# Statistics of the last two blocks and the key sums at other places in TensorE's order, one q group behind the first projection

## The diff under test

`stats(6)` stands one group of v later, `stats(7)` stands half a subtile of k and v plus the context earlier, `ksums` and `qproj(7, 1)` change places, the groups q(5, 5) and q(6, 1) stand later, and the numbering and ScalarE's evictions follow. No operation is added or left out.

```diff
@@ gq, gkv
     if i == 5:
-        return (120, 121, 122, 123, 140, 157, 182, 183)[j]
-    return 184 + j if i == 6 else 174 + j
+        return (120, 121, 122, 123, 140, 181, 182, 183)[j]
+    return 184 + j if i == 6 else 173 + j
...
-    return (124, 141, 158)[i - 5] + 4 * s + jt
+    return (124, 141, 157)[i - 5] + 4 * s + jt
@@ tensor_program
-                else:
-                    qproj(5, i - 2)
+                elif i == 6:
+                    qproj(5, 4)
                 for s in range(NSUB):
                     kvproj(i, s, 0, 2)
+                    if i == 6 and s == 1:
+                        stats(7)
+                    kvproj(i, s, 2, 3)
                     if i == 5 and s == 1:
                         stats(6)
-                    kvproj(i, s, 2, 4)
+                    kvproj(i, s, 3, 4)
                     context(NSUB * i + s - 1)
-                    if i < 5 and s == 0 or i == 6 and s == 1:
+                    if i < 5 and s == 0:
                         stats(i + 1)
             qproj(7, 0)
             context(NT - 1)
+            qproj(7, 1)
             ksums()
-            qproj(7, 1)
...
             qproj(7, 6)
             qproj(7, 7)
+            qproj(5, 5)
             qproj(5, 6)
             qproj(5, 7)
             qproj(6, 0)
-            qproj(6, 1)
             proj(0)
-            for j in range(2, 5):
+            for j in range(1, 4):
                 qproj(6, j)
             stats2(0)
-            for j in range(5, CK):
+            for j in range(4, CK):
                 qproj(6, j)
@@ scalar_program
-                        if i == 5 and s == 1 and jt == 1:
+                        if i == 5 and s == 1 and jt == 2:
                             rows(6)
-                    if i < 5 and s == 0 or i == 6 and s == 1:
+                        if i == 6 and s == 1 and jt == 1:
+                            rows(7)
+                    if i < 5 and s == 0:
                         rows(i + 1)
```

More of the change, by code:

```diff
@@ L708, in scalar_program @@
                         square(6, j)
[L709 to L713, removed]
+                elif i == 6:
+                    evict_q(5, 4)
+                    square(7, 5)
+                    square(7, 6)
                 for s in range(NSUB):
@@ L743, in scalar_program @@
             evict_q(7, 7)
+            evict_q(5, 5)
             evict_q(5, 6)
@@ L746, in scalar_program @@
             evict_q(6, 0)
-            evict_q(6, 1)
             for j in range(CK):
                 square2(0, j)
-            for j in range(2, 5):
+            for j in range(1, 4):
                 evict_q(6, j)
             rows2(0)
-            for j in range(5, CK):
+            for j in range(4, CK):
                 evict_q(6, j)
```

## The computation

```python
qkv = layernorm(x) @ w_qkv.T               # x: 8 x 4096 x 1024
q, k = relu(q), relu(k)                    # 16 heads of 64
ksum = k.sum(axis=-1)                      # over the 64 entries of a head
z = 1.0 / (einsum('bhd,bhdn->bhn', ksum, q) + eps)
context = einsum('bhdn,bhen->bhde', v, k)
x = x + (einsum('bhde,bhen->bhdn', context, q) * z) @ w_proj.T + b_proj
x = x + relu(layernorm(x) @ w1 + b1) @ w2 + b2     # 1024 -> 4096 -> 1024
```

## Where the time went without the edit

| What | Value |
|---|---|
| median of 3 runs | 1404.67 us (1403.49 to 1404.75) |
| the profiled execution's own time | 1404.98 us |
| its span, slowest core (core 5) | 1403.9 us |
| spans of the 8 cores | 1398.6 to 1403.9 us |
| TensorE matmul busy | 1375.7 us, 98% |
| VectorE busy | 619.9 us, 44% |
| ScalarE busy | 413.2 us, 29% |
| GpSimd busy | 249.7 us, 18% |

### One profiled run, no edit

One profiled execution on the slowest core, in us unless ns is written; L12 is line 12 of the kernel. 1 busy time (PEld: TensorE's weight loads), 2 busy tenths in 40 slices (PEclk: granted clock), 3 DMA queues, 4 the chain that ended last, 5 costly groups with the idle time before them and its releaser, 6 DMA issues.

```text
span 1403.9 us, 18738 instructions; the slowest of 8 cores (1398.6 to 1403.9 us)
## 1 busy us (share of the span) xinstructions
PE 1375.7 (98%) x6536; PEld 628.0 (45%) x6536; DVE 619.9 (44%) x923; ACT 413.2 (29%) x658; POOL 249.7 (18%) x188
## 2 busy tenths in 40 slices
PE   5999999999999999999999999999999999999999
PEld 1444444444444444444444444444444444444444
DVE  4356657572563443453334345433524443452122
ACT  3444444442532221222222113222221321222211
POOL 2032221222050121022003202200320220032000
PEclk8999999999999999999999999999999999999999
DMA  9956334501799003001200300020030003001001
GB/s 188 198 95 120 66 77 100 106 1 61 112 188 195 1 1 151 1 0 61 90 1 1 150 1 1 39 113 1 0 148 3 1 15 136 0 1 60 0 1 60
DMA packets 18155, 89.32 MB, mean 64 GB/s; under 512 B 2304, under 2 KB 2320, under 8 KB 12944
## 3 DMA queue, kind: packets, MB, share of 16 engines
q0 software_dynamic: 4704, 31.48, 13.7%
q1 hardware_dynamic: 13360, 56.63, 11.9%
HBM read 92.30 MB, written 25.17 MB: 84 GB/s over the span
## 4 chain that ended last, share of the span: by engine, by line
PE 94%; DMA 2%; DVE 2%; issue 1%; ACT 0%; POOL 0%; SPq 0%; DVEq 0%; ACTq 0%; POOLq 0%
PE PB L482 32%; PE PB L469 31%; PE PB L367 14%; PE PB L433 8%; PE PB L353 4%; PE PB L337 2%; PE PB L376 1%; DMA m_sb<-m_raw 1%; DMA x1f<-xb 1%; DMA wq_sb<-wq 1%; DVE lnx L848 0%; PE PB L454 0%; SPq L1165 0%; PE PB L406 0%; POOL kacc L1056 0%
## 5 line engine op out<-in xcount | busy, mean ns | idle before, releaser
L482 PE MATMUL PB<-h,w 128*128 128x512 bf16 x2048 | 449.8, 379 | 0.0
L469 PE MATMUL PB<-ln,w_sb 128*128 128x512 bf16 x2016 | 440.3, 379 | 0.3 <-ACT h L672 0.3
L672 ACT ACTIVATE h<-PB,b1c_sb 128x512 bf16<-128x512 f32 x256 | 175.6, 687 | 555.3 <-PE PB L469 547.2
L482 PEld LDWEIGHTS PB<-h,w 128*128 128x128 bf16 x2048 | 200.3, 98 | 242.0 <-issue 1.8
L469 PEld LDWEIGHTS PB<-ln,w_sb 128*128 128x128 bf16 x2016 | 197.2, 98 | 238.4 <-issue 0.7
L970 DVE TENSOR_TENSOR x1b<-x1b,PB 128x512 f32<-128x512 f32 x96 | 66.0, 687 | 133.9 <-PE PB L482 133.8
L367 PE MATMUL PB<-wk_sb,lnx 128*128 128x512 bf16 x512 | 116.9, 383 | 2.2 <-DVE lnx L848 2.2
L367 PE MATMUL PB<-wv_sb,lnx 128*128 128x512 bf16 x512 | 115.6, 379 | 0.0
L433 PE MATMUL PB<-qz,m_sb 128*128 128x512 bf16 x512 | 111.8, 379 | 1.4 <-DMA m_sb<-m_raw 1.4
L970 DVE TENSOR_TENSOR x1a<-x1a,PB 128x512 f32<-128x512 f32 x96 | 66.0, 687 | 90.2 <-PE PB L482 90.2
L1056 POOL TENSOR_TENSOR kacc<-kacc,kt 128x1024 f32<-128x1024 f32 x31 | 68.4, 2207 | 209.5 <-ACT kt L621 209.2
(11 more groups left out here) (126 smaller groups left out, 908.8 us busy)
## 6 DMA issues: line engine op xcount, KB each, us to landing
w_sb<-w POOLq DMA_DIRECT2D x8, 1024.0 KB, 19.2
qz<-qsc SPq DMA_DIRECT2D x8, 1024.0 KB, 9.9
w<-w POOLq DMA_DIRECT2D x4, 2048.0 KB, 26.5
x1b<-xb SPq DMA_DIRECT2D x4, 2048.0 KB, 8.1
outb<-x1a SPq DMA_DIRECT2D x16, 512.0 KB, 3.1
outb<-x1b SPq DMA_DIRECT2D x15, 512.0 KB, 2.7
xa<-xb POOLq DMA_DIRECT2D x6, 1024.0 KB, 9.9
x1a<-xb SPq DMA_DIRECT2D x3, 2048.0 KB, 8.1
```

What stands on the lines that cost most here:

```text
L469: mm = T.matmul(PB[n % 2][:, :], w1_sb[:, w // 4, c, (w % 4) * 128:(w % 4 + 1) * 128], ln2[:, c, :], start=(c == 0), stop=(c == CK - 1))
L482: mm = T.matmul(PB[2 + m % 2][:, :], w2_sb[k][:, wl, d * 128:(d + 1) * 128], h[:, wl, :], start=(wl == 0), stop=(wl == QW - 1))
L672: A.activation(h[:, wl, :], PB[bank][:, :], AF.Relu, bias=b1c[:, QW * k + wl:QW * k + wl + 1]).then_inc(s_hev, 1)
```

## A guess before measuring

TensorE was taken as busy nearly throughout, so only its gaps between 260 and 420 us could be won: mainly 3.0 to 4.0 at lnx and 1.2 to 1.7 before the feed-forward part, summed to 5 us of 1404.67, or 1399.7 (1397.5 to 1402.2).

## Measured

Change in run time: -0.27%.

The kernel after takes 1401.4 us (median of ten runs) against 1404.58 us before (1403.31 to 1408.0). The ratio is 0.9973, with a 95% interval of 0.9962 to 0.9984: faster by 0.27%, or 3.8 us by the ratio, 2.2 to 5.3 by its interval.

A forecast was written before the change was run, and what follows sets the result against it.

The forecast's parts named there:

- block 6's statistics stop waiting, block 7's begin to wait about 1.3 us; the two cancel: TensorE at both statistics: one v group put ahead covers block 6's 1.23 us wait; block 7's gains about 1.3.
- the gap at lnx of block 7: TensorE before block 7's k groups: 2.18 us idle plus about 1.7 of slow matmuls, 4.0 together; 3.0 to 4.0 won.
- the moved group fills the wait at the second normalization: Four q groups instead of three before the feed-forward part fill TensorE's wait of 1.33 us and some tenths; 1.2 to 1.7 won.
- the key sums stop waiting, but the folds behind them wait: Behind q(7, 1) the key sums lose their 0.51 us wait, but folds wait for the copied sums; 0.1 is left.
- the wait for the folded matrix stays: TensorE's wait for the folded matrix is unchanged, as six groups still cover it.
- the sum is 5 us, 1399.7: Whole kernel: 5 us won of 1404.67, giving 1399.7 us; the slowest core may win less, as cores differ in these gaps.
- The slower side: GpSimd's key sums delay VectorE's block 7 sums, TensorE idles over 2 us; about 1407.5 us; chance of slower 0.02.

## Review

### Why the prediction was right

**Main cause.** Block 7's statistics stood too late, so that TensorE idled 2.18 us for its normalized block, `lnx`. Put half a subtile earlier, alone, they took that wait away and brought the time from 1404.47 to 1401.91 us. The stretch of TensorE around the change (from the context product ahead of block 6's statistics to the first denominator matmul of block 1 in the feed-forward part, mean over the 8 cores) fell by 2.84 us, of the 4.29 of the whole change. The moved q group, q(5, 5) taken from in front of that wait and q(6, 1) put behind the first projection, added another 1.24 (193.48 to 192.24), and only on top of this: alone it made the kernel slower, 1406.84 us.

**Forecast: block 6's statistics stop waiting, block 7's begin to wait about 1.3 us; the two cancel.** Right. The waits were 1.23 and 0 before, 0 and 1.40 after. With block 6's statistics and the key sums at their old places, and the other two moves made, the stretch was 192.24 us against 192.03, the time 1401.09 against 1401.4. So two of the four moves bring nothing that these runs resolve.

**Forecast: the gap at lnx of block 7, 2.18 us idle and then 16 matmuls in 5.30 us instead of 3.62, is 4.0 us; 0 to 1 of it remains.** The mechanism was right, and nothing remained: in the kernel after, lnx was ready 2.15 us before TensorE came. But the term was mis-sized, because it was read from the slowest core. The idle time stood on all 8 cores, the slow matmuls (16 in 5.30 us) on 3 of them only; so the gap cost 2.3 us on five cores and 4.0 on three (on core 5 the last matmul spacing is complete at 321.18, the next start is 323.52, and 1.7 is 5.30 less 3.62), 3.0 on the mean, where 3.0 to 4.0 was forecast. The run with block 7's statistics alone gives the same by core: the stretch of core 2, without slow matmuls, fell by 2.16 us (195.03 to 192.87), that of core 5, with them, by 4.14 (198.11 to 193.97). The 2.15 us to spare were not foreseen: 2.07 of them came from VectorE's chain, which took 17.32 us from the statistics to the last lnx tile, where it had taken 19.39. Without this luck lnx would have come just in time (0.08 us), about as forecast; with the statistics moved alone it would still have been 1.8 us early, so that the gain does not rest on it.

**Forecast: the moved group fills the wait at the second normalization; 1.2 to 1.7 won.** Right in size: the last part of the stretch, from the first projection on, took up a group of 1.73 us and grew by 0.29, from 78.48 to 78.77 us, so that 1.44 us were hidden. What the forecast did not say is that this holds only together with the earlier statistics. With the group moved and the statistics at their old place, the wait for lnx grew from 2.18 to 3.90 us, the whole group, and slow matmuls came on 7 cores instead of 3.

**Forecast: the key sums stop waiting, but the folds behind them wait; 0.1 is left.** Right: 0.51 us at the key sums became 0.42 at the first fold, and what ends that wait is VectorE's copy of the sums.

**Forecast: the wait for the folded matrix stays.** Right: from the first fold to the projection it was 21.99 us on the mean core before and 22.05 after. The six groups in front of it still do not cover it on the odd cores, which idle 1.1 to 1.2 us there after the change and 1.3 to 1.4 before.

**Forecast: the sum is 5 us, 1399.7; the slowest core may win less.** The range held 1401.4, but the middle was 1.7 us low; the times alone, 2.2 to 5.3 us by the ratio's interval, do not exclude 5. The sum fits the cores that had the slow matmuls: there the stretch fell by 4.92 to 5.70 us, on the slowest core before, core 5, from which the rows came, from 198.11 to 192.41. Two things took from it. The mean core wins only 4.29, as the other five fell by 3.46 to 3.87; over 22 runs of the kernel before and 7 of the kernel after, too, the mean span of a core fell by 4.1 us, and that of the slowest core of a run by 3.9. And in the profiled executions the slowest core is also picked by the start: core 6, the slowest after, began its first k group at 61.05 us, core 5 of before at 57.36, and the 3.69 us between them are still there at the start of the stretch (266.38 and 262.69). That is ahead of all that the change touches. The stretch of core 6 after is 6.3 us shorter than that of core 5 before (0.9 of it because core 6 waits 0.51 us for the folded matrix, core 5 had waited 1.42), and 6.3 less 3.7 is the 2.6 us by which the spans differ, 1403.9 to 1401.3. Nothing speaks for the late start being an effect of the change: over the profiled executions of the five kernels, which are the same up to there, the latest of 8 cores came to the stretch at 264.2 (before), 266.4 (after), 264.0, 265.1 and 266.0 us.

**The slower side did not come.** The forecast gave 1407.5 us if TensorE idled over 2 us at block 7's earlier statistics, ran slowly after it and still waited for lnx. It idled 1.40 us there, no matmul behind it was slow, and lnx was early.

### What to carry to other kernels

Work that fills a gap is worth something only when it is taken from a place that does not wait for the same chain: a group taken from in front of a wait makes that wait longer by as much, until the chain behind the wait is started earlier. So bring the producer forward first, and then move the filler. And read a gap on all cores before it is priced: an idle time that stands on every core can be followed by a clock drop on some of them, and the slowest core shows the dearest case.

### What was not expected of the hardware

**A short gap lowers the clock on some cores only.** Behind the same idle time of 2.18 us, at lnx of block 7, the granted clock fell on 3 of 8 cores and not on the others: on core 5 of the kernel before, the stretch from 323.5 to 327 us has a granted clock of 0.67 as a mean of the two levels, 1.2 and 2.4 GHz, while core 0 has 1.00 from 320 to 330 us. Behind 3.90 us, with the q group moved alone, it fell on 7 of 8, for 1.3 to 1.7 us of loss; behind 1.40 us, at block 7's statistics after the change, on none. The Trainium skill says in "TensorE: Matmul & The Clock Gate", section "What's actually happening", that the gate knows only half rate and full rate, and that the place of the transition at a kernel's start differs from run to run. Here, in the middle of a kernel, whether it falls differs from core to core. With the two rates the trace agrees: the 16 slow matmuls of core 5 take 5.14 us from their start to that of the next group (323.52 to 328.66), 1.69 more than the usual 3.45, which is what eight matmuls at half rate (8 x 0.216 us more) would add.

**VectorE's multiplications with two operands in SBUF stand still while GpSimd adds keys.** This is why lnx came 2.07 us sooner after its statistics than before. The rows of the kernel before, core 5, VectorE and then GpSimd, and GpSimd of the kernel after, core 6:

```profile
309.03 3.23 DVE L837 TENSOR_TENSOR tmp<-xa,rstd 128x512 f32<-128x512 bf16 x2 [0.24 <-DVE PB L811]
...
316.36 0.68 DVE L848 TENSOR_TENSOR lnx<-tmp,PB 128x512 bf16<-128x512 f32 x1
317.14 2.15 DVE L837 TENSOR_TENSOR tmp<-xa,rstd 128x512 f32<-128x512 bf16 x1
319.21 0.67 DVE L848 TENSOR_TENSOR lnx<-tmp,PB 128x512 bf16<-128x512 f32 x1
319.99 0.69 DVE L837 TENSOR_TENSOR tmp<-xa,rstd 128x512 f32<-128x512 bf16 x1
```

```profile
309.26 2.45 POOL L1056 TENSOR_TENSOR kacc<-kacc,kt 128x1024 f32<-128x1024 f32 x1 [6.09 <-ACT kt L621]
316.61 2.12 POOL L1056 TENSOR_TENSOR kacc<-kacc,kt 128x1024 f32<-128x1024 f32 x1 [4.90 <-ACT kt L621]
```

```profile
313.12 2.12 POOL L1060 TENSOR_TENSOR kacc<-kacc,kt 128x1024 f32<-128x1024 f32 x1 [7.54 <-ACT kt L624]
320.48 2.13 POOL L1060 TENSOR_TENSOR kacc<-kacc,kt 128x1024 f32<-128x1024 f32 x1 [5.23 <-ACT kt L624]
```

The multiplication that begins at 317.14, inside a key sum that ends at 318.73, takes 2.15 us where its like takes 0.69; it ends 0.56 us after the key sum, about one multiplication later. Two of the multiplications of block 7 were held so in the kernel before (the other is in the pair that took 3.23 us from 309.03, where the pair from 309.00 in the kernel after takes 1.29), and one after (2.01 us from 313.78). The extra times are 1.94 + 1.46 us before and 1.32 after; the 2.08 between them is the 2.07 by which the chain is shorter. It is so on all 8 cores, and by the place of the statistics: two are held in the kernel before and with the q group moved alone, one in the three kernels with the earlier statistics. The Trainium skill states this in "SBUF — State Buffer", section "Who interferes with whom": "A DVE instruction with two SBUF inputs contends with a GpSimd instruction that reads SBUF", and issue order decides which of the two is blocked. The trace agrees: the multiplication at 317.14 came 0.53 us after a key sum and was held, while the key sum at 309.26, which came during a multiplication, took 2.45 us instead of 2.12. Additions that read one operand from PSUM were not held: of the pair from 319.89 in the kernel after the second begins about when a key sum does (320.48), and the pair takes its usual 1.28 us. The change did not aim at this.

**Odd and even cores wait differently for the same copy.** The folded matrix, moved by DMA from `m_raw` to `m_sb`, let TensorE wait 1.1 to 1.5 us on cores 1, 3, 5 and 7 in all five profiled executions, and 0 to 0.6 us on cores 0, 2, 4 and 6. No run here shows why.
